# Query, key, value and gate products of an attention and experts kernel: from one f32 product to three float32r passes over high and low parts

**Profiler page.** The page is one execution under the profiler, slowest core; times in us unless marked ns, Lnnn a source line. Parts: engine busy times, 40 slices in busy tenths (PEclk is TensorE's granted clock), DMA queues, the critical chain, the costliest instruction groups (busy, mean ns, idle before and its releaser), DMA issues.

```text
span 400.5 us, 8010 instructions
## 1 busy us (share of the span) xinstructions
PE 326.8 (82%) x2001; PEld 261.5 (65%) x2001; DVE 267.3 (67%) x1331; ACT 173.0 (43%) x398; POOL 148.9 (37%) x176
## 2 busy tenths in 40 slices
PE   2867999989988999999798888999999899990000
PEld 1525566655654666666797878999999799990000
DVE  5277765268889687877698585443343478993893
ACT  1367164424662275745535145334434333340540
POOL 6000000000006710670077777777775433542030
PEclk9996999999999999999999699999999989997555
DMA  4997101992011301113277266777766796646211
GB/s 125 353 424 305 51 3 34 434 424 80 4 50 34 107 20 53 43 53 125 87 219 217 97 204 185 221 232 229 228 219 226 197 306 231 205 130 201 97 53 52
DMA packets 47803, 65.69 MB, mean 164 GB/s; under 512 B 6312, under 2 KB 33200, under 8 KB 46480
## 3 DMA queue, kind: packets, MB, share of 16 engines
q1 hardware_dynamic: 43216, 55.81, 41.1%
q0 software_dynamic: 4544, 9.38, 7.3%
HBM read 15.95 MB, written 28.77 MB: 112 GB/s over the span
## 4 chain that ended last, share of the span: by engine, by line
PE 39%; DVE 29%; issue 12%; POOL 9%; ACT 7%; DMA 2%; DVEq 0%; POOLq 0%; SPq 0%
PE psO L777 8%; POOL results L529 7%; PE psO L802 7%; PE psS L793 7%; PE psW L728 3%; PE psS L688 2%; PE psS L686 2%; PE psS L687 2%; ACT QK L604 2%; DVE bst L873 2%; DVE QK L982 2%; PE psW L748 2%; ACT probs L657 1%; DVE scrap L1159 1%; DVE proj_gate L1000 1%
## 5 line engine op out<-in xcount | busy, mean ns | idle before, releaser
L521 POOL DMA_INDIRECT sorted_x<-rec,slots x64 | 62.3, 974 | 171.1 <-DVEq L1062 152.5
L529 POOL DMA_INDIRECT results<-yo,rows x78 | 76.1, 975 | 46.9 <-DVE yo L1128 34.1
L802 PE MATMUL psO<-wdn,probs 128*128 x624 | 85.5, 281 | 5.2 <-ACT probs L621 2.8
L621 ACT ACTIVATE probs<-psS 128x512 f32<-128x512 f32 x78 | 46.5, 597 | 92.7 <-PE psS L793 91.4
L793 PE MATMUL psS<-xe,w_tile 128*128 128x128 f32 x624 | 85.1, 281 | 0.3 <-ACT xe L624 0.3
L802 PEld LDWEIGHTS psO<-wdn,probs 128*128 128x128 f32 x624 | 77.4, 195 | 7.8 <-issue 7.3
L793 PEld LDWEIGHTS psS<-xe,w_tile 128*128 128x128 f32 x624 | 78.5, 197 | 0.6 <-issue 0.6
L657 ACT ACTIVATE probs<-psS,neg_log_s,r_k 128x1024 f32<-128x1024 f32 x32 | 38.4, 1201 | 60.1 <-PE psS L688 60.1
L777 PE MATMUL psO<-probs,v_gate 128*128 128x512 f32 x128 | 60.2, 593 | 0.0
L1128 DVE COPY yo<-psO 128x128 f32<-128x128 f32 x78 | 22.6, 290 | 46.3 <-PE psO L802 43.0
L686 PE MATMUL psS<-qT_hi,kT_hi 128*128 128x512 f32 x64 | 37.8, 591 | 0.0
(11 more groups left out here) (205 smaller groups left out, 447.8 us busy)
## 6 DMA issues: line engine op xcount, KB each, us to landing
w_tile<-wup SPq DMA_DIRECT2D x78, 256.0 KB
sorted_x<-yo SPq DMA_DIRECT2D x2, 8450.0 KB, 25.7
xin<-sorted_x SPq DMA_DIRECT2D x78, 65.0 KB
X<-in_L_attn_x_dram SPq DMA_DIRECT2D x4, 512.0 KB, 5.7
stage_up<-in_L_ffn_w_up_dram SPq DMA_DIRECT2D x8, 256.0 KB, 3.0
stage_dn<-in_L_ffn_w_down_dram SPq DMA_DIRECT2D x8, 256.0 KB, 3.3
QK<-results SPq DMA_DIRECT2D x4, 512.0 KB, 4.7
v_gate<-results SPq DMA_DIRECT2D x4, 512.0 KB, 5.9
```

What stands on the lines that cost most here:

```text
L521: pool.indirect_dma_start(xs[h][:, :], bass.IndirectOffsetOnAxis(ap=slots[:, h, c, t:t + 1], axis=0), rec[:, h * HT + t, :], None).then_in ...
L529: pool.indirect_dma_start(zs_dram[h][:, :], bass.IndirectOffsetOnAxis(ap=rows[:, h, i:i + 1], axis=0), yo[:, t % OUTS, :], None).then_inc( ...
L621: act.activation(hT[:, t % 2, :], psU[:, t % 2, :], ACT.Gelu).then_inc(hT_ready, 1)
L802: ins = pe.matmul(psY[:, t % 2, :], hT[:, t % 2, c * P:(c + 1) * P], w, start=(c == 0), stop=(c == IC - 1))
```

**Starting point.**

| | before |
|---|---|
| time, median of 3 | 400.3 us (400.18 to 401.79) |
| profiled execution | 402.25 us, span 400.5 us |
| TensorE (PE) busy | 326.8 us, 82% |
| VectorE (DVE) busy | 267.3 us, 67% |
| ScalarE (ACT) busy | 173.0 us, 43% |
| GpSimd (POOL) busy | 148.9 us, 37% |
| granted TensorE clock, mean | 0.934 of full speed |
| PE busy in 42 to 72 us, second batch being prepared | 28.96 of 30 us |
| PE, DVE busy in 103 to 133 us | 26.99, 24.94 of 30 us |

**Task.**

```python
x = x + _layernorm(_L0_attn_ref(_layernorm(x), Wq, bq, Wk, bk, Wv, bv, Wo, bo, layerscale))
x = x + _layernorm(_L0_ffn_ref(_layernorm(x), gate_w, expert_bias, w_up, w_down))

# in _L0_attn_ref
q = jnp.einsum('bsd,ed->bse', x, Wq) + bq
k = jnp.einsum('bsd,ed->bse', x, Wk) + bk
v = jnp.einsum('bsd,ed->bse', x, Wv) + bv
qn = _layer_norm(q)
kn = _layer_norm(k)
scores = jnp.einsum('bse,bte->bst', qn, kn) / jnp.sqrt(jnp.float32(D))
attn = jax.nn.sigmoid(scores - jnp.log(jnp.float32(S)))
out = jnp.einsum('bst,bte->bse', attn, v)
proj = jnp.einsum('bsd,ed->bse', out, Wo) + bo
return proj * layerscale
```

**Change tried.** The transposed input and the folded weights are each kept as two float32r tensors: a high part, which ScalarE's copy rounds to float32r, and a low part, the difference of the PSUM value and the high part, written by VectorE. The product is made by the function `split3`, which is unchanged: high x high, high x low and low x high, added up in PSUM. The steps `wc` and `xT` thus have VectorE as a second reader, behind ScalarE, in the count of readers by which banks are given back. The first product of each batch now waits for VectorE's low parts. In `dve_step`, VectorE waits for the step's copy on ScalarE before it subtracts.

```diff
--- before.py
+++ after.py
@@ -102,7 +102,7 @@
         stage_dn = sb("stage_dn", [P, 2, I])
         wnat = sb("wnat", [P, 4, P])
         w_half = sb("w_half", [P, 3 * P + E])
-        w_qkv = sb("w_qkv", [P, 3 * P + E])
+        w_hi, w_lo = (sb(n, [P, 3 * P + E], F32R) for n in ("w_qkv_hi", "w_qkv_lo"))
         w_o = sb("w_o", [P, P])
         b_col = sb("b_col", [P, 5])
         b_row = sb("b_row", [P, 3 * P + E])
@@ -116,7 +116,7 @@
         centre_ls = sb("centre_ls", [P, P])
         before = sb("before", [P, P])
         neg_log_s = sb("neg_log_s", [P, 1])
-        xT = sb("xT", [P, S])
+        xT_hi, xT_lo = (sb(n, [P, S], F32R) for n in ("xT_hi", "xT_lo"))
         kT_hi = sb("kT_hi", [P, 2, S], F32R)
         kT_lo = sb("kT_lo", [P, 2, S], F32R)
         qT_hi = sb("qT_hi", [P, 2, S], F32R)
@@ -335,7 +335,7 @@
             final_beside.setdefault(BESIDE + n * (STEPS - 1 - BESIDE) // len(pieces), []).append(piece)
 
 
-        READERS = {"wa": "A", "gt": "A", "wv": "A", "wb": "A", "wc": "A", "xT": "A", "qkv": "V", "qT": "AV", "kT": "AV", "pj": "V",
+        READERS = {"wa": "A", "gt": "A", "wv": "A", "wb": "A", "wc": "AV", "xT": "AV", "qkv": "V", "qT": "AV", "kT": "AV", "pj": "V",
                    "wu": "A", "wd": "A", "rt": "V"}
         steps = [s for _, _, s in plan if s is not None]
         number = {s: n for n, s in enumerate(steps)}
@@ -577,11 +577,11 @@
                     act.activation(b_row[:, 0:3 * P], W[:, 0:3 * P], ACT.Copy).then_inc(act_drained, 1)
                 elif kind == "wc":
                     act.activation(ident_gate[:, P:], W[:, 3 * P:3 * P + E], ACT.Copy)
-                    act.activation(w_qkv[:, :], W[:, 0:3 * P + E], ACT.Copy).then_inc(act_drained, 1)
+                    act.activation(w_hi[:, :], W[:, 0:3 * P + E], ACT.Copy).then_inc(act_drained, 1)
                 elif kind == "gt":
                     act.activation(w_half[:, 3 * P:], W[:, 0:E], ACT.Copy).then_inc(act_drained, 1)
                 elif kind == "xT":
-                    act.activation(xT[:, cols], W, ACT.Copy).then_inc(act_drained, 1)
+                    act.activation(xT_hi[:, cols], W, ACT.Copy).then_inc(act_drained, 1)
                 elif kind == "qT":
                     act.activation(qT_hi[:, b % 2, cols], W, ACT.Copy).then_inc(act_drained, 1)
                 elif kind == "kT":
@@ -722,10 +722,11 @@
                         ins = pe.transpose(W[:, t * P:(t + 1) * P], X[:, b * BT + g * GT + t, :], ident[:, :])
                 elif kind == "qkv":
                     if g == 0:
-                        pe.wait_ge(act_drained, act_at[("xT", b, 1)])
+                        pe.wait_ge(dve_drained, dve_at[("xT", b, 1)])
                         if b == 0:
-                            pe.wait_ge(act_drained, act_at[("wc", 0, 0)])
-                    ins = pe.matmul(W[:, 0:3 * P + E], xT[:, g * P:(g + 1) * P], w_qkv[:, :], start=True, stop=True)
+                            pe.wait_ge(dve_drained, dve_at[("wc", 0, 0)])
+                    rows_of = slice(g * P, (g + 1) * P)
+                    ins = split3(W[:, 0:3 * P + E], (xT_hi[:, rows_of], xT_lo[:, rows_of]), (w_hi[:, :], w_lo[:, :]))
                 elif kind in ("qT", "kT"):
                     if kind == "qT":
                         pe.wait_ge(qs_ready, QG * b + g + 1)
@@ -989,6 +990,10 @@
                                                        op0=ALU.mult, op1=ALU.add, accum_out=ss[:, a, g:g + 1])
                     if b > 0:
                         own.settle(dve, ins)
+                elif kind == "wc":
+                    dve.tensor_tensor(w_lo[:, :], W[:, 0:3 * P + E], w_hi[:, :].bitcast(F32), ALU.subtract).then_inc(dve_drained, 1)
+                elif kind == "xT":
+                    dve.tensor_tensor(xT_lo[:, cols], W, xT_hi[:, cols].bitcast(F32), ALU.subtract).then_inc(dve_drained, 1)
                 elif kind == "qT":
                     dve.tensor_tensor(qT_lo[:, b % 2, cols], W, qT_hi[:, b % 2, cols].bitcast(F32), ALU.subtract
                                       ).then_inc(dve_drained, 1)
```

**Estimate beforehand.** The prediction took VectorE, seldom the products, to bound the stages that the products sit in. Setup and first batch 0.6, second batch 2.55, fourth 1.4, less 1.0 given back, made +3.5: 403.8 us, range 401.3 to 405.6.

**After the run.** Change in run time: +2.5%.

The changed kernel takes 410.87 us (median of 4, 409.73 to 412.15) against 400.82 for the kernel before beside it: 1.0249 times as long, with a 95% interval of 1.021 to 1.0289. It is 10.05 us slower; 3.5 were forecast. The profiled executions took 402.25 us before and 412.15 after, both above their medians, so times are compared by medians and markers of two traces to about 1 us.

The account below looks back on a forecast made before the run.

Parts of the forecast that it names:

- Slower, since the low parts land on VectorE where it paces: Whole kernel: products seldom bound their stages, the new low parts land on VectorE where it does; +3.5 us, slower 0.74.
- Setup and first batch +0.6, as 1.6 for waits less 1.0 from shorter products: Setup: bias product about 1.0 us later, a weights subtraction of about 0.6; first batch's 8 products give back 1.0.
- Second batch +2.55: Two subtractions stand ahead of VectorE's statistics, the second waiting for ScalarE's copy; statistics start near 37.4, not 34.85: +2.55 us.
- Third batch: VectorE idles for 10 us, nothing: Third batch: VectorE idles for 10 us there, so the low parts cost nothing.
- Fourth batch: VectorE is busy from the statistics to the evictions, +1.4: Fourth batch: statistics at 112.86 are in the chain and VectorE is busy from them to the evictions: +1.4 us.
- Given back by the shorter products: 1.0 in the first batch and 1.0 later: 1.0 us off the first batch's 8 products; 1.0 where the chain passes through about eight products of later batches.
- The strongest way to the other side in the prediction: TensorE paces batches two to four: 3.9 us saved against 1.6 of setup, time 398.0 us; faster was given 0.09.

**Why the direction was right and the size wrong.**

**The main cause.** The new low parts on VectorE, with what their place in its order holds up, are the whole loss. With the subtractions, their waits and the two-reader banks put into the old kernel and the f32 product left as it was, the kernel took 411.73 us against 400.06 (1.0300 times); the full change is 1.0249 times. With the three-pass product alone, and no low parts, it took 399.16 (0.9981 times, interval 0.9955 to 1.0008). What the forecast missed in it is above all the place: a low part that waits for ScalarE's copy stands ahead of a batch's statistics. With the same subtractions behind the statistics, and the bank given back by ScalarE alone, the kernel took 404.42 us (1.0121 times), and about half of the loss was gone.

Where the lateness arose, in us, read from the starts of VectorE's first and last `QK` eviction of each batch and of the fourth batch's statistics. The columns are the forecast, the changed kernel, the old kernel with the low parts added, and the changed kernel with its low parts behind the statistics:

| stage | forecast | changed | low parts alone | behind the statistics |
|---|---|---|---|---|
| to the first batch's last eviction | +0.6 | +1.87 | +2.38 | +0.88 |
| to the second batch's first | +2.55 | +2.60 | +2.62 | +2.64 |
| through the second batch's evictions | none | +1.06 | +1.49 | +0.22 |
| to the third batch's first | 0 | +1.18 | +1.31 | -0.29 |
| through the third batch's evictions | none | +1.35 | +0.03 | +0.02 |
| to the fourth batch's first | +1.4 | +3.15 | +3.22 | +1.14 |
| sum at the fourth batch's first | | +11.21 | +11.05 | +4.61 |

**"Slower, since the low parts land on VectorE where it paces": right, in direction.** The prediction said 403.8 us, at most 405.6; the measured time is 410.87.

**"Setup and first batch +0.6, as 1.6 for waits less 1.0 from shorter products": the first term right, the second too large.** The first product started 1.53 us later. The last of the batch's eight products was evicted 1.87 us later (27.26 against 25.39): the passes came to the full pace only at about 24.6 us. In the changed kernel with only the third batch's statistics moved ahead they came to it at 21.3 us, and that eviction was 1.03 us later. The products alone, with no low parts, brought it forward by 0.42 (24.97).

**"Second batch +2.55": right.** The statistics wait for both low parts and so for ScalarE's second copy, and the changed kernel lost 2.60 us from the first batch's last eviction to the second batch's first.

**"Third batch: VectorE idles for 10 us, nothing": this step failed.** Idle time of an in-order engine was taken as room for new work. Before, that idle time came after the batch's statistics, which need only the input and ran at 62.45, 15 us ahead of need. The low part needs ScalarE's copy, which starts at 77.28, and it stands ahead of the statistics in the order. So VectorE waited 10.28 us in front of the low part, and only then did 1.2 us of subtractions and 5.2 us of statistics. The product's last pass started at 83.00 and its first eviction at 84.33. This cost 1.18 us, and 1.31 with the low parts alone. When the subtractions were cut to 16 columns (0.17 us for 0.69), the wait ahead of them was still 10.27 us and 1.77% of the 3.00% remained: the order and the waits are the larger part by these medians, VectorE's own time the smaller. Putting only this batch's statistics ahead made this stage 0.30 us shorter than before, but gave no measurable time in all (1.0252 times), so it's one part and not the main one. The Trainium skill, "Perfetto Trace Analysis", section "Tensor Engine Instruction (MATMUL, LD_WEIGHTS)", says that VectorE, ScalarE and GpSimd take their instructions strictly in order; by that rule, the trace agrees: in the changed kernel the statistics start right behind the low part after the 10.28 us.

**"Fourth batch: VectorE is busy from the statistics to the evictions, +1.4": the same error, and the term less than half of what it measured.** The forecast counted the two subtractions and not VectorE's wait in front of them. Before, the statistics followed earlier work without a wait; in the changed kernel VectorE first waited 1.72 us for ScalarE's copy and then subtracted for 1.2. That made 2.81 us to the start of the statistics, and 0.34 more to the eviction. With the low parts behind the statistics, nothing was lost ahead of the statistics and 1.14 in all: the subtractions themselves, near what was forecast.

**A term that the forecast didn't have: stretches at half pace, 2.4 us.** With VectorE late, TensorE waited longer for its evictions: 2.17 us in the second batch and 1.79 in the third. Behind both waits its passes started 0.33 (392 columns) and 0.43 us apart (512 columns) for some 3 us, against 0.18 and 0.23 at the full pace, and VectorE then waited for products. This cost 1.06 and 1.35 us. The kernel with the low parts alone had only the first of the two stretches. With only the third batch's statistics ahead, TensorE's longest wait in that batch's evictions was 0.74 us and a stretch at a granted clock of 0.50 cost 1.7 us all the same, so what sets it off stays open.

**A longer wait for a bank, which cost little here.** The bank of the transposes is also the bank of the routing product two steps on, and it's now given back only after VectorE's subtraction: that product waited 2.40 us, for VectorE, where it had waited 1.55 for ScalarE. TensorE then fell to the lower clock. The windows of before, ahead of that product and behind it:

```profile
core 0: us, PE busy (x) PEld busy (x) DVE busy (x) ACT busy (x) POOL busy (x), PEclk, DMA share, GB/s
112.90:114.40 1.50, 0.01 (x1) 0.00 (x0) 1.50 (x8) 1.50 (x3) 0.00 (x0) 1.00 0.00 0
114.40:117.60 3.20, 3.14 (x12) 2.06 (x13) 2.74 (x21) 0.49 (x2) 0.00 (x0) 1.00 0.00 0
```

and of the changed kernel:

```profile
120.95:123.30 2.35, 0.00 (x0) 0.03 (x1) 0.79 (x2) 1.94 (x3) 0.00 (x0) 1.00 0.00 0
123.30:126.50 3.20, 3.20 (x8) 1.65 (x9) 3.06 (x20) 0.00 (x0) 0.00 (x0) 0.57 0.00 0
```

The granted clock behind the wait is 1.00 (2.4 GHz) before and 0.57 after, which is mostly the lower level, 1.2 GHz. From the routing product to the next scores TensorE took 1.87 us before (114.46 to 116.33) and 3.23 after (123.30 to 126.53). The Trainium skill, "TensorE: Matmul & The Clock Gate", section "What's actually happening", says that the clock sits at 1.2 GHz unless recent activity lifts it to 2.4; this pair of windows agrees. These 1.4 us don't show in the batch's first eviction: from the start of the statistics to it are 8.70 us here, of which VectorE is idle for 0.51, and both numbers are the same with the low parts alone, where the product had waited 2.40 us too and the granted clock stayed at 1.00 from 103 to 133 us.

**The clock isn't the main cause all the same.** The kernel with the low parts alone lost as much by the end of the attention, 11.30 us against 11.46, with one half-pace stretch fewer in its evictions.

**"Given back by the shorter products: 1.0 in the first batch and 1.0 later": half of it or less.** The products alone brought the end of the attention forward by 0.76 us and the median by 0.9. Three f32r passes cost 3 x 0.18 against 0.67, as estimated, but VectorE's evictions pace most of the products: in the second to fourth batches they start 1.33 to 1.34 us apart within a run of three, in the kernel before and in this one alike. (32 times 0.12 are 3.8 us and not 3.9; the sum doesn't use it.)

**What supports the cause from the other side.** With the low parts computed by GpSimd from a second ScalarE copy, the kernel took 1.0155 times the old time, though a subtraction takes 1.27 us there and not 0.69. With them still on VectorE, but behind each batch's statistics and with banks given back by ScalarE alone, it took 1.0121 times, 404.42 us: about half of the 2.49% gone with no VectorE work taken away. That kernel changes the order and the reader of the bank at once. Its routing product still waited 2.03 us, so more than half of the 0.85 us by which that wait had grown was still there, and much of the gain in the table lies ahead of the third and the fourth batch's first evictions (1.47 and 2.01 us of 6.60); that speaks for the order, but the two were not run apart. What is left there (+4.54 at the end of the attention) stays unresolved in part: the setup, the low parts that the second batch's products wait for, and ScalarE's added copies are all in it. The strongest way to the other side in the prediction, that TensorE paces batches two to four, VectorE absorbs its delays and all 3.9 us of saving count, is refuted: the products alone saved 0.9 us, and TensorE's waits for evictions grew from 2.1 to 7.1 us.

**What to carry to other kernels.**

Before you give an engine new work in its idle time, look at what stands behind that place in its order, and how far ahead of need it ran: an instruction that waits for a late producer takes away the lead of everything behind it, and a short one does that as well as a long one. A second reader of a shared PSUM bank also delays whoever uses the bank next, even a step that has nothing to do with the change (2.40 us of wait for 1.55 here); look whether that step paces anything. Put such work behind what is independent of it, and give the bank back with the first copy.

**What the runs showed of the hardware.**

- The granted clock didn't show the slow start. In the kernel with the low parts on VectorE and three-pass products, passes of 392 columns started 0.33 us apart until about 24.6 us, twice the later 0.18, while the windows from 16 to 28 us say 1.00.
- When the full pace comes differs between like kernels: at about 24.6 us in the changed kernel, and at about 21.3 us with only a later batch's order changed. Its first eviction of the second batch was 0.83 us earlier for it (43.58 against 44.41), so single profiles of such variants can't be compared more finely than that.
- A wait of 2.40 us on TensorE was followed by the lower clock in one kernel (0.57) and not in the one with the low parts alone; a wait of 2.03 us, in the kernel with low parts behind the statistics, was not either. With only the third batch's statistics ahead, the granted clock fell to 0.50 (90 to 92 us) though no wait of the batch's products was above 0.74 us.
- GpSimd's subtraction of two 128x512 SBUF operands to float32r took 1.27 us, VectorE's 0.69, the same as VectorE's from PSUM (0.69).
